# Head 0's second block of scores moved to the end of its round

### Which function is being tuned?

```python
xn = _layernorm(x)
# attention, 16 heads of 64, causal
q = rope(xn @ Wq.T + bq) * scale; k = rope(xn @ Wk.T + bk); v = xn @ Wv.T + bv
dots = einsum('bnih,bnjh->bnij', q, k); dots = where(i < j, -1e5, dots)
attn_out = einsum('bnij,bnjh->bnih', softmax(dots), v).reshape(b, l, d) @ Wo.T + bo
# 8 dense experts, gated
g = softmax(xn @ gate_w + gate_b); w = g * (g >= 0.1); w = w / sum(w)
ffn_out = sum_e w[:, e:e+1] * (xn @ expert_w[e] + expert_b[e])
return x + attn_out + ffn_out
```

### Which lines change?

In `lower_rows`, the two matmuls of head 0's scores for slot m+1 move from between the lower halves of X and Y to behind the lower half of Y. Nothing else is edited; `round_of` weaves the halves by the same rule.

```diff
@@ lower_rows
                     mm.then_inc(s_hx, 1)
                 yield 512
             yield LEFT
-            yield scores(s, m + 1, 0, 0)
-            yield scores(s, m + 1, 0, 1)
             yield TURN
             t.wait_ge(s_hy, s * (NSLOT // 2) + j + 1)
             for fc in range(NFC):
@@
                 if fc == NFC - 1:
                     mm.then_inc(s_mo, 1)
                 yield 512
+            yield scores(s, m + 1, 0, 0)
+            yield scores(s, m + 1, 0, 1)
```

### What did one profiled run look like?

How to read it: one execution, slowest core, us unless ns; L and a number is a source line. 1 busy time by engine, 2 the same in 40 slices (tenths; PEclk the granted TensorE clock), 3 DMA queues, 4 the chain that set the end, 5 groups by cost and what they waited for, 6 DMA issues and landing times.

```text
span 1777.2 us, 40013 instructions; the slowest of 8 cores (1771.8 to 1777.2 us)
## 1 busy us (share of the span) xinstructions
PE 1732.9 (98%) x15186; PEld 959.5 (54%) x15186; DVE 798.7 (45%) x1618; ACT 850.4 (48%) x882; POOL 192.4 (11%) x188
## 2 busy tenths in 40 slices
PE   4999999999999999999999999999999999999999
PEld 2444456666666664444444444666666666554444
DVE  5577434443444434643316773333333343334433
ACT  4433367777777761204311324777777777430000
POOL 0366300000000000000004671000000000000000
PEclk9999999999999999999999999999999999999999
DMA  9545501111116215152623545111111261312133
GB/s 263 92 94 111 147 30 37 37 38 25 38 37 195 71 28 138 25 95 59 197 102 104 115 93 140 26 25 26 25 25 26 65 175 26 96 48 48 32 93 136
DMA packets 53556, 141.46 MB, mean 80 GB/s; under 512 B 9472, under 2 KB 9728, under 8 KB 46720
## 3 DMA queue, kind: packets, MB, share of 16 engines
q0 software_dynamic: 7776, 50.74, 16.3%
q1 hardware_dynamic: 45600, 88.19, 15.7%
HBM read 147.68 MB, written 25.17 MB: 97 GB/s over the span
## 4 chain that ended last, share of the span: by engine, by line
PE 94%; DVE 2%; DMA 1%; issue 1%; ACT 0%; POOL 0%; SPq 0%; DVEq 0%; ACTq 0%; POOLq 0%
PE PA L389 36%; PE PA L379 24%; PE PB L500 7%; PE PS L333 6%; PE PS L555 6%; PE PA L555 6%; PE PS L407 6%; PE PB L355 1%; PE PS L522 1%; PE PA L374 1%; DMA s_gws<-gw 1%; PE PS L318 1%; DVE s_st L624 0%; DVE s_R L685 0%; DMA s_kT<-x 0%
## 5 line engine op out<-in xcount | busy, mean ns | idle before, releaser
L389 PE MATMUL PA<-s_w,s_xnT 64*128 64x512 bf16 (+1 forms) x4960 | 731.2, 376 | 5.5 <-DVE s_R L685 2.4
L950 ACT ACTIVATE s_Z<-PS,s_negm 128x1024 bf16<-128x1024 f32 (+1 forms) x588 | 590.4, 1034 | 234.6 <-PE PS L407 227.9
L685 DVE SCALAR_TENSOR_TENSOR s_R<-PA,s_wcol,s_R 128x512 f32<-128x512 f32 x512 | 369.5, 748 | 713.6 <-PE PA L389 522.5
L389 PEld LDWEIGHTS PA<-s_w,s_xnT 64*128 64x128 bf16 (+1 forms) x4960 | 353.4, 93 | 246.8 <-issue 116.7
L379 PE MATMUL PA<-s_w,s_xnT 128*128 128x512 bf16 x1536 | 339.8, 379 | 1.7 <-DVE s_R L685 1.6
L407 PE MATMUL PS<-s_qo,s_kT 64*128 64x512 bf16 (+3 forms) x1280 | 293.2, 344 | 0.0
L379 PEld LDWEIGHTS PA<-s_w,s_xnT 128*128 128x128 bf16 x1536 | 148.0, 98 | 175.0 <-issue 5.5
L969 POOL DMA_DIRECT2D s_w<-wex x36 | 19.2, 533 | 1286.1 <-PE PA L389 920.7
L500 PEld LDWEIGHTS PB<-s_vh,s_Z 128*128 128x128 bf16 x4036 | 141.3, 97 | 15.9 <-issue 0.8
L500 PE MATMUL PB<-s_vh,s_Z 128*128 128x65 bf16 x4036 | 148.2, 193 | 0.6 <-DVE s_Z L713 0.6
L904 ACT ACTIVATE s_XS<-s_R 128x1024 bf16<-128x1024 bf16 x32 | 33.8, 1057 | 211.5 <-POOL s_R L1009 211.5
(11 more groups left out here) (98 smaller groups left out, 959.8 us busy)
## 6 DMA issues: line engine op xcount, KB each, us to landing
s_w<-wex POOLq DMA_DIRECT2D x36, 1024.0 KB, 9.1
s_R<-x SPq DMA_DIRECT2D x64, 256.0 KB, 5.2
s_kT<-x SPq DMA_DIRECT2D x16, 512.0 KB, 5.1
s_w<-wqk POOLq DMA_DIRECT2D x8, 1024.0 KB, 9.9
s_kT<-s_R SPq DMA_DIRECT2D x128, 64.0 KB, 2.0
s_qo<-s_R SPq DMA_DIRECT2D x128, 64.0 KB, 2.1
part<-s_R SPq DMA_DIRECT2D x32, 256.0 KB, 4.0
s_kT<-part SPq DMA_DIRECT2D x32, 256.0 KB, 8.0
```

The source lines that it names most:

```text
L389: return t.matmul(P[tt % 2][:, 0:512], xnT[lo:lo + n, fc * L + tt * 128: fc * L + (tt + 1) * 128], W[load_no(s, "ex", p // 8, p % 8) % 2][ ...
L685: v.scalar_tensor_tensor(a, bank[:, 0:512], wcol[:, tt * 8 + e: tt * 8 + e + 1], a, op0=ALU.mult, op1=ALU.add).then_inc(s_ac, 1)
L950: sc.activation(pt_head(m, h).rearrange("p (k c) -> p k c", k=2)[:, :, off:512], PS[:, h * 1024:(h + 1) * 1024].rearrange("p (k c) -> p k ...
```

### What were the times without the change?

| | |
|---|---|
| time, median of 3 runs | 1779.05 us (1778.7 to 1779.82) |
| profiled execution: its time | 1778.75 us |
| its span, slowest core | 1777.2 us (cores 1771.8 to 1777.2) |
| busy: TensorE (PE) | 1732.9 us, 98% |
| busy: ScalarE (ACT) | 850.4 us, 48% |
| busy: VectorE (DVE) | 798.7 us, 45% |
| granted TensorE clock | 1.0 on all cores |

### What was expected?

The prediction took TensorE to bound the attention stage (94% of the chain of waits). About 19 us of waits for the exponential against 11 us back from earlier evictions gave +8 us: 1787 us, range 1772 to 1806.

### Faster or slower?

Run time went up by 0.68%.

The changed kernel takes 1791.27 us (median of 6 runs, 1790.91 to 1791.98) against 1779.16 us: 12.1 us more, ratio 1.0068 with a 95% interval of 1.0057 to 1.0078. The profiled execution spans 1789.7 us on its slowest core (cores 1783.7 to 1789.7), with the clock granted in full on all cores. In some executions the cores of one die or of both are granted a lower clock and take longer; the times and timelines here are of executions without it, and the only trace of the kernel before with halved evictions alone is one with it, so no duration is read from it.

A forecast was written before the change was run, and what follows sets the result against it.

The forecast's parts named there:

- the mechanism of the loss: Attention rounds without a diagonal block: head 0's second exponential starts later, so the next round's first scores wait for it.
- the kind of the gain: End of a round: tile Y's lower steps end about 0.3 us earlier, so VectorE's two evictions free tile X's bank earlier.
- The wait's size: Ahead of the next round's first scores: a stall of 0.1 to 0.3 us, 96 x 0.2 us, about 19 us.
- The loop: Head 0's late scores through the exponential back to TensorE: 0.48, 1.11 and some 0.08 us, about 1.66 us.
- The gain: Earlier evictions in the attention stage: 0.15 us in some 70 of 160 rounds, 11 us back.
- one pause: TensorE waiting for tile X's bank, after 510.80 until 511.09 us; 0.15 us of it counted as gained per round.
- The order by itself: Attention rounds: matmuls and columns in each half stay the same, both halves end a round together; no cost counted.
- The way to the other side: Last scores issued a little earlier, exponential just in time, only the earlier evictions count: 1770 us; faster had chance 0.25.

### Why was the prediction right?

It said slower, 1787 us with a range of 1772 to 1806; measured were 1791.27 us. The direction was right, and so was the mechanism of the loss and the kind of the gain. Three terms of the sum were of the wrong size, and that 1787 us lay near is in part luck.

**The main cause.** Head 0's second scores of a round now come last in it, so their exponential starts last, and it hasn't read the PSUM banks when the next round wants to write its first scores there. TensorE's queue stands still meanwhile, the other half of the array with it. With that one exponential cut from 1.11 to 0.69 us in the changed kernel, in the rounds without a diagonal block, the time falls from 1791.27 to 1767.99 us: the wait costs 23.3 us. The same cut in the kernel before changes nothing (ratio 0.9998), so it isn't ScalarE's load. The Trainium skill, "TensorE: Matmul & The Clock Gate", section "Architectural detail", calls TensorE's queue a partial reorder window that can pull weight loads ahead of matmuls in flight. It speaks of loads alone, and the trace agrees in that no matmul passes a waiting one: the other half's next step starts at 514.51 us, 0.01 us behind the scores that waited since the step at 513.99 us. Its weight load didn't pass them either (514.50 us).

**The wait's size: somewhat small.** The prediction took 0.1 to 0.3 us in six rounds of ten, 19 us in all. It was right about which rounds: the diagonal ones have no wait behind them but for 0.06 us or less. The waits were 0.15 to 0.50 us, and grew by 22.3 us over 152 of the 160 rounds, read from timelines of both kernels. Two readings made it small. The loop was priced as 0.48 us from the last scores to the exponential, 1.11 us for it and 0.08 us back to TensorE, about 1.66 us. The first two hold, but the 0.08 us stood in no row: in the changed kernel it is 0.14 us behind each of the 94 rounds without a diagonal block among the 152, so the loop takes 1.74 us. And it was set against the 1.49 to 1.55 us from the last scores to the next first scores in the kernel before, as if TensorE worked all that time. Behind the round without a diagonal block in window 1 (the second of the four windows of 512 queries) these are 1.52 us on average, and 0.27 us of them were idle, 0.13 us ahead of the upper rows' first step and 0.14 us ahead of the scores; with the exponential and the evictions halved 0.05 us of it is left. The first went with the change, and the second is where the wait for the exponential now stands, so 1.24 us of work is left against the loop's 1.74 us: the 0.50 us measured. Behind the other rounds the work is 1.35 to 1.60 us, which gives their 0.15 to 0.39 us in the same way.

**The gain: too small, and seen in one place only.** The prediction gave 11 us back, because tile Y's lower steps end earlier and VectorE's two evictions (it adds a finished tile to the sums, which frees the tile's PSUM bank) free tile X's bank earlier. That was read from one pause, of which it took 0.15 us in 70 rounds; its rows show 0.29 us from the scores to the load behind the pause, and a count of 70 stands in none of them. Halved evictions take about 22 us off the kernel before. With the exponential halved in both columns, so that its wait hides nothing, halving the evictions takes 1780.19 - 1759.12 = 21.1 us off the order before, and 1767.99 - 1762.93 = 5.1 us off the new order. By the summed lengths of the 152 rounds on the slowest cores it is 833.2 - 815.2 = 18.0 us and 821.2 - 818.3 = 2.9 us. So of 18 to 21 us that evictions cost the order before, the new one has taken back some 16 us (15.1 us by the rounds). What was overlooked is that the evictions hold up other places too: the upper rows' first step, which needs tile Y's bank, and through a late start of the lower rows the change of tiles in the middle. Behind the round without a diagonal block in window 1 it is 0.84 us from the values to the next first step in the kernel before and 0.71 us with the exponential and the evictions halved; in the first round of window 2 it is 2.22 us from head 1's first scores to its second, and 2.05 us with both halved. A row with 0.15 us idle ahead of the upper rows' first weight load stood among the prediction's own and wasn't used.

**The order by itself: left out.** The prediction took it as free, since the columns in each half are the same. With exponential and evictions halved the new order took 1762.93 us against 1759.12 us, 3.8 us that the measured times separate only weakly. The traces of the two do: 817.3 to 818.3 us over 152 rounds against 813.0 to 815.2 us, on every core. The columns are the same, but the lower half now ends its round behind the upper one, 0.03 us later than the round ended before; why is open.

Taken from the measured times, the three terms are 23.3 - 16.0 + 3.8 = 11.1 us. That they give the difference of 1791.27 and 1780.19 us proves nothing, since they are differences of the same five times; that the 152 rounds give 23.9, 15.1 and 3.1 us, term by term and independently, does support them. The 1.0 us up to the measured 12.1 us is the difference between the kernel before and its run with the exponential halved, too small to be told from nothing (ratio 0.9998). The prediction had 19 - 11 + 0 = 8 us. It was off by 4 us (the wait), 5 us (the gain) and 4 us (the order), and since the gain's error goes the other way they partly cancelled.

**The way to the other side.** It was named as 1770 us: the exponential just in time, and only the earlier evictions counting. The changed kernel with the exponential halved shows what such a kernel takes, 1767.99 us. It failed because the exponential ends 0.15 to 0.50 us too late in the rounds without a diagonal block.

### What carries over to other kernels?

Moving work within an engine's queue without changing its amount still moves the moment at which its consumer starts, and so the moment at which the consumer gives the buffer back. Price that loop first: issue to consumer, the consumer, and the way back, against what lies between this producer and the next one that wants the buffer. Count only the work there: 0.27 us of the 1.52 us here were idle, and no longer there to be counted on once the evictions came earlier. An engine that is busy for half of the span and has 0% of the chain can become the limit, if its work is pressed into one end of the round.

A move can have a real gain and lose more than it. The two are told apart by shortening each consumer alone, in both orders, and by both at once, because a longer wait can hide a shorter one. Here it hid little: halved evictions gave 3.2 us in the changed kernel as it is and 5.1 us with the exponential's wait gone, a difference that the times don't separate (2.3 and 2.9 us by the rounds).

Count the records of a group before believing its busy time: as many matmuls as weight loads should be there. Where they aren't, read another core of the same execution.

### What was unexpected of the hardware?

In the kernel before, the evictions are 748 ns each and VectorE is busy for 45% of the span, yet halving them in the attention stage alone takes about 22 us off, 1.3%. The views of waits put next to nothing of this down to VectorE (2.4 us for the expert steps over the whole kernel): most waits of the interleaved half-row matmuls show as idle time of the weight load by "issue". The rows of the expert steps, first two of the kernel before (busy, mean ns, idle), then the loads of the same kernel with the exponential and the evictions halved, where that part fell by 42 us:

```profile
L389 PE MATMUL PA<-s_w,s_xnT 64*128 64x512 bf16 (+1 forms) x4960 | 731.2, 376 | 5.5 <-DVE s_R L685 2.4
L389 PEld LDWEIGHTS PA<-s_w,s_xnT 64*128 64x128 bf16 (+1 forms) x4960 | 353.4, 93 | 246.8 <-issue 116.7
L389 PEld LDWEIGHTS PA<-s_w,s_xnT 64*128 64x128 bf16 (+1 forms) x4960 | 348.1, 94 | 225.5 <-issue 74.9
```

The missing records aren't a thin scatter, and they don't go with the change. The slowest core of the changed kernel has 39764 instructions where 40013 were executed, and of the 249 that are missing 158 are the 128-row step that ends the rounds. In the same execution core 4 has 39764 too and the other six cores have all 40013; in the kernel before it is the same two cores, 2 and 4, and in all six shortened kernels, which ran on two chips, cores 0 and 6. Pages show the slowest core, which was a complete one before the change and one of the two after it, so the comparison of two pages showed a fall of 20 us that no core had. Why these cores lose records was not tested.
